# Three of four softmax heads transposed in 32x32 blocks by VectorE and reordered through DRAM

## What was changed

The four tiles of heads 0, 1 and 2 are no longer flipped by TensorE and copied by ScalarE. VectorE transposes each 128x512 tile in 32x32 blocks into a buffer `turned` (two of them, one head each), two slots after the tile. When a head's four tiles are done, the sync engine's queue writes `turned` to a DRAM tensor in four transfers of 32 partitions each, waits for them, and reads the whole head back into `probT` in one transfer, where `head_values` reads it in another order of columns. `head_values` waits for the three reads; VectorE waits for the read of the head two before it on before it refills a `turned` buffer. Head 3 and the dense tiles are flipped as before. The two normalisations (`centre_x1`, `write_out`) move from VectorE to ScalarE as activations with scale and bias, for which GpSimd computes minus mean times inverse deviation. `f2_all` has one buffer in place of two; each head of it is loaded by itself after the last read of that head.

```diff
 LAG_C = LAG_T - 1
+LAG_B = 2
+MOVED = 3
+FIRST_MOVED, END_MOVED = NB, (1 + MOVED) * NB
+Q = 32
+QS = P // Q
 DENSE = 0
...
+        moved = FIRST_MOVED <= s - lag < END_MOVED
+        return [s - lag] if self.has_tile(s - lag) and not moved else []
+
+    def flip_no(self, s):
+
+        if s < NB:
+            return self.flip_base + s
+        return self.flip_base + NB * self.dense + s - END_MOVED
+
+    def block_no(self, s):
+
+        return self.g * (MOVED * NB) + s - FIRST_MOVED
+
+    def moved_unit(self, h):
+
+        return self.g * MOVED + h
 
     def tile(self, s):
 
...
+        blocks_dram = nc.dram_tensor("blocks_dram", [2, QS, Q, NB, QS, P], F32, kind="Internal").ap()
...
+            def load_f2(t, h):
+
+                g, q = t.g, 1 - t.p
+                sp.wait_ge(s_logit, NB * (t.unit(h) + 1))
+                sp.nop(nofuse=True)
+                sp.dma_start(f2_all[:, h, :].rearrange("p (b c) -> p b c", b=NB),
+                             f_dram[q:q + 1, :, h, :].broadcast_to([P, NB, P])).then_inc(s_f2_all[h], 16)
+
+            def move_blocks(t, h):
+
+                unit = t.moved_unit(h)
+                sp.wait_ge(s_blocks, NB * (unit + 1))
+                if due(t.g):
+                    sp.wait_ge(s_value, t.g)
+                sp.nop(nofuse=True)
+                staged = blocks_dram[unit % 2]
+                for a in range(QS):
+                    sp.dma_start(staged[:, :, :, a, :].rearrange("c r j n -> r j c n"),
+                                 turned[unit % 2][a * Q:(a + 1) * Q, :, :].rearrange("r (j c) n -> r j c n", c=QS))\
+                        .then_inc(s_staged, 16)
+                sp.wait_ge(s_staged, 16 * QS * (unit + 1))
+                sp.nop(nofuse=True)
+                sp.dma_start(probT[h][:], staged.rearrange("c r j a n -> (c r) j (a n)")).then_inc(s_moved[h], 16)
...
-                    if t.prev:
-                        sp.wait_ge(s_logit, g * H * NB)
-                        sp.nop(nofuse=True)
-                    for h in range(H):
-                        sp.dma_start(f2_all[q][:, h, :].rearrange("p (b c) -> p b c", b=NB),
-                                     f_dram[q:q + 1, :, h, :].broadcast_to([P, NB, P])).then_inc(s_f2_all[q], 16)
-
-                if g + 2 < GRAPHS:
-                    sp.wait_ge(s_side, (t.side["first_sp1"] if g == 0 else t.before.side["sp1"]) + 1)
-                    sp.nop(nofuse=True)
-                    load_xT(g + 2)
+                    load_f2(t, 0)
+                    load_f2(t, 1)
 
                 if t.heads:
                     if t.prev:
                         sp.wait_ge(s_y, g)
                         sp.nop(nofuse=True)
                     sp.dma_start(x_sb[:], rows(x, g)).then_inc(s_x, 16)
+                if t.next:
+                    load_f2(t, 2)
+                if t.heads:
+                    move_blocks(t, 0)
+                if g + 2 < GRAPHS:
+                    sp.wait_ge(s_side, (t.side["first_sp1"] if g == 0 else t.before.side["sp1"]) + 1)
+                    sp.nop(nofuse=True)
+                    load_xT(g + 2)
+                if t.next:
+                    load_f2(t, 3)
+                if t.heads and MOVED > 1:
+                    move_blocks(t, 1)
                 if t.dense:
                     sp.wait_ge(s_out, g - 1)
                     sp.nop(nofuse=True)
                     sp.dma_start(rows(out, g - 2), out_sb[:]).then_inc(s_stored, 16)
+                if t.heads and MOVED > 2:
+                    move_blocks(t, 2)
...
             def flip_tile(t, s):
-                n = t.tile(s)
-                pe.wait_ge(s_exp, n + 1)
+                n = t.flip_no(s)
+                pe.wait_ge(s_exp, t.tile(s) + 1)
                 if due(n - 1):
                     pe.wait_ge(s_probT, n - 1)
                 elif n == 0:
...
             def head_values(t):
 
                 o = 1 - t.p
-                pe.wait_ge(s_probT, t.tile(-1) + 1)
+                pe.wait_ge(s_probT, t.flip_no(-1) + 1)
+                for h in range(MOVED):
+                    pe.wait_ge(s_moved[h], moves(t.before.moved_unit(h))[1])
                 if due(t.g - 1):
                     pe.wait_ge(s_x1, t.g - 1)
                 for b in range(NB):
                     for h in range(H):
-                        mm = nc.tensor.matmul(headsT[h * D:(h + 1) * D, :], support[o][:, b, h * D:(h + 1) * D],
-                                              probT[h][:, :, b * P:(b + 1) * P],
+                        if h < MOVED:
+                            probs = probT[h][:, b, :].rearrange("p (a i r) -> p i a r", a=QS, i=NB)
+                        else:
+                            probs = probT[h][:, :, b * P:(b + 1) * P]
+                        mm = nc.tensor.matmul(headsT[h * D:(h + 1) * D, :], support[o][:, b, h * D:(h + 1) * D], probs,
                                               start=(b == 0), stop=(b == NB - 1), tile_position=(0, h * D))
                 mm.then_inc(s_value, 1)
...
+            def write_out(graph):
+
+                act.wait_ge(s_rstd2, 2 * (graph + 1))
+                if due(graph):
+                    act.wait_ge(s_stored, 16 * graph)
+                for b in range(NB):
+                    op = nc.scalar.activation(out_sb[:, b, :], y2[:, b, :], ACT.Identity, scale=rstd2[:, b:b + 1],
+                                              bias=centre2[:, b:b + 1])
+                op.then_inc(s_out, 1)
+
+            def centre_x1(t):
+
+                act.wait_ge(s_rstd, 2 * t.g)
+                if t.dense:
+                    act.wait_ge(s_side_read, t.side["o3"] + 1)
+                for b in range(NB):
+                    op = nc.scalar.activation(x1[:, b, :], chain[:, b, :], ACT.Identity, scale=rstd[:, b:b + 1],
+                                              bias=centre[:, b:b + 1])
+                op.then_inc(s_x1, 1)
+
             def exp_tile(t, s):
                 n = t.tile(s)
                 act.wait_ge(s_masked, n + 1)
-                if due(n - RING + 1):
-                    act.wait_ge(s_flip, n - RING + 1)
+                if s >= FIRST_MOVED + NB:
+                    act.wait_ge(s_blocks, t.block_no(s - RING) + 1)
+                elif due(n - RING + 1):
+                    act.wait_ge(s_flip, t.flip_no(s - RING if s < NB or t.dense else s - NB - RING) + 1)
                 if s < NB:
                     i = s - DENSE
                     op = nc.scalar.activation(prob[s % RING][:], neg_h[s % RING][:], ACT.Exp,
...
                 op.then_inc(s_exp, 1)
 
...
+            def flip_blocks(t, s):
+
+                h, i = UNITS[s - s % NB], s % NB
+                unit = t.moved_unit(h)
+                dve.wait_ge(s_exp, t.tile(s) + 1)
+                if i == 0 and due(unit - 1):
+                    of, count = moves(unit - 2)
+                    dve.wait_ge(s_moved[of], count)
+                nc.vector.transpose(out=turned[unit % 2][:, :, i * Q:(i + 1) * Q],
+                                    in_=prob[s % RING][:].rearrange("p (k r) -> p k r", r=Q)).then_inc(s_blocks, 1)
...
+                    if t.heads and FIRST_MOVED <= s - LAG_B < END_MOVED:
+                        flip_blocks(t, s - LAG_B)
...
-            def inverse_std(total, shifted, scale, s_steps, s_shift, done, g):
+            def inverse_std(total, shifted, scale, centre, s_steps, s_shift, done, g):
 
                 pool.wait_ge(s_steps, 2 * g)
                 pool.nop(nofuse=True)
                 nc.gpsimd.tensor_scalar(shifted[:], total[:, :, 1], EPS, None, ALU.add).then_inc(s_shift, 1)
-                pool.wait_ge(s_shift, g)
+                nc.gpsimd.tensor_scalar(centre[:], total[:, :, 0], -1.0, None, ALU.mult).then_inc(s_shift, 1)
+                pool.wait_ge(s_shift, 2 * g - 1)
                 nc.gpsimd.tensor_tensor(scale[:], shifted[:], half[:], ALU.pow).then_inc(done, 1)
+                pool.wait_ge(s_shift, 2 * g)
+                pool.wait_ge(done, 2 * g - 1)
+                pool.nop(nofuse=True)
+                nc.gpsimd.tensor_tensor(centre[:], centre[:], scale[:], ALU.mult).then_inc(done, 1)
```

More of the change, by code:

```diff
@@ L111, in __init__ @@
         self.base = before.base + NB * before.dense + H * NB * before.heads if before else 0
+        self.flip_base = before.flip_base + NB * before.dense + (H - MOVED) * NB * before.heads if before else 0
     def has_tile(self, s):
@@ L123, in due_now @@
             return (SECOND_FLIPS if lag == LAG_T else SECOND_COPIES).get(s, ())
-        return [s - lag] if self.has_tile(s - lag) else []
+        moved = FIRST_MOVED <= s - lag < END_MOVED
[8 more added lines that the diff above has]
+        return self.g * MOVED + h
     def tile(self, s):
@@ L171, in build @@
         wp = sb("wp", [P, 2 * P])
-        uv_row = sb("uv_row", [P, 2, P])
         w_f = sb("w_f", [P, D])
-        bias_rows = sb("bias_rows", [P, 2, P])
         bias_row = sb("bias_row", [P, P])
@@ L194, in build @@
         f_rows = sb("f_rows", [P, P])
```

(37 more changed lines are left out.)

## The program it belongs to

```python
def layer0(x, adj):                       # per graph, 4 heads of 32
    support = (x @ weight) by head
    f1, f2 = support . weight_u, support . weight_v
    w = leaky(f1 + f2)                    # 512 x 512 a head
    masked = w @ adj
    attn = softmax over masked != 0, else 0
    out = attn @ support                  # needs attn with its columns on partitions
    return tanh(out + bias + x @ proj_w.T + proj_b)

def layer1(x, mask):
    v, q, k = relu(x @ Wv.T + bv), relu(x @ Wq.T + bq), relu(x @ Wk.T + bk)
    h = clip(q @ k.T * mask, 0, 9e13) - 9e15 * (1 - mask)
    return softmax(h) @ v

x = layernorm(x + layer0(x, adj))
x = layernorm(x + layer1(x, adj))
```

## Baseline

| | before |
|---|---|
| median of 3 runs | 935.62 us (933.46 to 937.48) |
| the profiled execution, and its span | 934.79 us, 932.9 us |
| TensorE busy | 897.0 us (96%) |
| ScalarE busy | 707.4 us (76%) |
| VectorE busy | 646.5 us (69%) |
| GpSimd busy | 545.1 us (58%) |
| DMA traffic | 47.75 MB, 51 GB/s over the span |
| granted TensorE clock, mean | 0.991 |

### One profiled run, no edit

How to read it: one execution, slowest core, us unless ns; L and a number is a source line. 1 busy time by engine, 2 the same in 40 slices (tenths; PEclk the granted TensorE clock), 3 DMA queues, 4 the chain that set the end, 5 groups by cost and what they waited for, 6 DMA issues and landing times. The chain is left out here.

```text
span 932.9 us, 15962 instructions
## 1 busy us (share of the span) xinstructions
PE 897.0 (96%) x5080; PEld 682.0 (73%) x5080; DVE 646.5 (69%) x1662; ACT 707.4 (76%) x1488; POOL 545.1 (58%) x402
## 2 busy tenths in 40 slices
PE   5989999999999999999999999999999999999975
PEld 2776778686877868777786877868687786877843
DVE  3554777677767768767676777768776776877664
ACT  4867788777878877787877878877787887777643
POOL 3756657574774847467484765757477484746310
PEclk9999999999999999999999999999999999999998
DMA  4223030211312022131211213031132202200000
GB/s 141 43 78 109 6 71 1 79 50 57 72 57 53 19 67 62 58 71 35 62 33 61 68 57 69 3 80 48 57 72 57 62 11 67 50 12 13 12 1 23
DMA packets 63346, 47.75 MB, mean 51 GB/s; under 512 B 2720, under 2 KB 53024, under 8 KB 63264
## 3 DMA queue, kind: packets, MB, share of 16 engines
q1 hardware_dynamic: 62832, 46.15, 19.1%
q10 hardware_dynamic: 432, 0.59, 0.2%
HBM read 41.55 MB, written 5.18 MB: 50 GB/s over the span
## 5 line engine op out<-in xcount | busy, mean ns | idle before, releaser
L399 PE MATMUL score<-adj_r,w_hi 128*128 128x512 f32 x1024 | 313.9, 428 | 4.4 <-POOL w_lo L881 2.4
L881 POOL TENSOR_TENSOR w_lo<-w,w_hi 128x1024 fp32r<-128x1024 f32 x126 | 301.6, 2394 | 10.3
L645 DVE TENSOR_SCALAR zero_pen<-score 128x512 bf16<-128x512 f32 x256 | 175.5, 685 | 164.7 <-PE score L399 164.4
L399 PE MATMUL score<-adj_r,w_lo 128*128 128x512 f32 x1024 | 277.8, 393 | 0.0
L554 ACT ACTIVATE prob<-neg_h,neg_max 128x512 f32<-128x512 f32 x256 | 184.4, 720 | 83.8 <-DVE neg_max L655 81.6
L565 ACT COPY probT<-flip 128x512 f32<-128x512 f32 x320 | 185.1, 579 | 81.0 <-PE flip L418 79.7
L399 PEld LDWEIGHTS score<-adj_r,w_lo 128*128 128x128 f32 x1024 | 192.8, 188 | 44.3
L399 PEld LDWEIGHTS score<-adj_r,w_hi 128*128 128x128 f32 x1024 | 178.5, 189 | 56.6 <-issue 27.1
L418 PEld LDWEIGHTS flip<-ident,prob 128*128 128x128 f32 x1280 | 158.5, 140 | 69.0 <-issue 31.6
L582 ACT ACTIVATE w<-f_all,f,row_scale 128x512 f32<-128x512 f32 x252 | 200.3, 814 | 3.2 <-issue 3.2
L655 DVE CUSTOM_DVE_ANT_0 neg_h<-score,zero_pen 128x512 f32<-128x512 f32 x256 | 177.0, 692 | 34.5 <-DVE zero_pen L645 1.2
(11 more groups left out here) (87 smaller groups left out, 767.7 us busy)
## 6 DMA issues: line engine op xcount, KB each, us to landing
adj_sb<-in_adj SPq DMA_DIRECT2D x15, 1024.0 KB, 5.7
f_all<-f_rows_dram SPq DMA_DIRECT2D x60, 256.0 KB, 9.9
xT_sb<-in_xT SPq DMA_DIRECT2D x16, 256.0 KB, 13.4
x_sb<-in_x SPq DMA_DIRECT2D x16, 256.0 KB, 7.4
out<-out_sb SPq DMA_DIRECT2D x16, 256.0 KB, 2.5
f_rows_dram<-f_rows SPq DMA_DIRECT2D x15, 64.0 KB, 1.5
adj_sb<-in_adj ACTq DMA_DIRECT2D x2, 256.0 KB, 7.2
adj_sb<-in_adj SPq DMA_DIRECT2D x2, 256.0 KB, 8.0
```

Source lines behind the costliest of these rows:

```text
L399: mm = nc.tensor.matmul(score[s % RING][:], part[:, b, i * P:(i + 1) * P], adj_r[t.p][:, b, :], start=(part is w_hi[k] and b == 0), stop=( ...
L645: nc.vector.tensor_scalar(zero_pen[s % 2][:], score[s % RING][:], 0.0, -BIG, ALU.is_equal, ALU.mult).then_inc(s_pen, 1)
L881: nc.gpsimd.tensor_tensor(w_lo[h % 2][:, part, :], w[h % 2][:, part, :], w_hi[h % 2][:, part, :].bitcast(F32), ALU.subtract).then_inc(s_lo, 1)
```

## Timing with the edit

Change in run time: +14.9%.

The changed kernel takes 1074.76 us (median of 4 runs, 1071.37 to 1079.45) against 935.52 us: 1.1492 times the time before, 95% interval 1.1442 to 1.1542. It is 14.9% slower where about 7.5% faster was forecast, and lies outside the range.

The account below looks back on a forecast made before the run. The prediction took TensorE's work to set the time in steady state: 935.6 - 115 + 24 + 24 + 5 = about 874 us, lowered to 865 us because the waits overlap in part, range 828 to 930.

Parts of the forecast that it names:

- TensorE's gain: TensorE: 12 of a graph's 20 tile flips removed at 0.60 us each, 7.2 us a graph, 115 us in 16 graphs.
- VectorE: 24 us forecast: VectorE: waits from its twelve added block flips a graph, put at 1.5 us a graph, added to the time as 24 us.
- little slack is left: VectorE: busy time rises from 40.2 to about 44.5 us of a period that could be 48.3, so waits will show.
- The way through DRAM: 24 us forecast for its waits: Moved heads' DRAM transfers: at least 12 to 16 us in series, about the time available; stalls 1.5 us a graph, 24 us.
- The other deadline: VectorE's buffer reuse: head 0 must be moved through DRAM between slots 9 and 14 to free its buffer.
- The 5 us forecast for the end: End of the kernel: about 5 us more stalls where the last graphs drain.
- The way to slower that the forecast named: DRAM moves: slow 512-byte pieces, some 7 us longer a head, both deadlines missed, about 1040 us; chance of slower 0.15.

## Review

### Why the forecast of a faster kernel was wrong

The main cause: the work taken off TensorE came back as time in which TensorE stands still, by two ways, each dearer than the gain of 40 us: waiting behind VectorE, 72 us, and waiting for the heads to come back from DRAM, 81 us with the lower clock that follows. Built up one part at a time, from 935.5 us:

- Without the twelve tile flips, and with almost nothing in their place, the kernel took 895.2 us: a gain of 40 us.
- With VectorE's full block flips added, still without DRAM, it took 967.4 us: 72 us more.
- With the writes and reads added, but TensorE not waiting for them, it took 993.6 us: 26 us more, about 21 of them while the pipeline fills.
- With TensorE waiting for them, the changed kernel takes 1074.8 us: 81 us more, the largest part.

The parts depend on each other: with the DRAM path whole, cutting the flips to a sixteenth gave back only 29 us (1046.1 us), because the head slots became shorter and the wait for DRAM longer.

**TensorE's gain: 115 us forecast, 40 measured.** The forecast took 0.60 us a tile, the busy time of the group of flips. The next product overlaps its end, as the trace before shows (start us, us):

```profile
446.46 0.60 PE L418 MATMUL flip<-ident,prob 128*128 128x128 f32 x4
446.89 1.02 PE L407 MATMUL score<-kT,qT 128*128 128x512 f32 x2
```

So a tile holds TensorE for 0.43 us, 83 us in all. Without the flips TensorE's waits rise from 0.2 to 2.3 us a graph, some 33 us: small products of several kinds use one PSUM bank in turn, and the next must wait until VectorE or ScalarE has read the last, a wait that the flips had covered. The other 10 us were not traced.

**VectorE: 24 us forecast, 72 measured.** The price of a flip was right (0.70 us against 0.685). What failed is the step "little slack is left", with waits put at 1.5 us a graph, which averaged VectorE over the whole period. All twelve flips fall in the slots of the heads. There a tile takes VectorE 2.03 us (from one flip at 443.56 us to the next at 445.59) before any of its other work, while the eight products of a score tile take TensorE 1.82 us (488.94 to 490.76 us in the changed kernel):

```profile
488.94 1.08 PE L459 MATMUL score<-adj_r,w_hi 128*128 128x512 f32 x4
...
490.76 1.06 PE L533 MATMUL side<-wp,xT_sb 128*128 128x256 f32 x4
```

So VectorE sets the pace there, and its slack lies in other slots, where it waits for TensorE. Without any DRAM, the stretch from the first flip of a graph to the last is 31.0 us with full flips and 26.2 with flips of a sixteenth: 4.9 us more, and the whole period of a graph grew by 5.0. The growth shows as TensorE's waits for that one bank, whose readers follow the masks and flips on VectorE in order: 2.3 us a graph with the small flips, 7.0 with the full ones. Putting the flip at the end of the slot changed the time by 0.8% only.

**The way through DRAM: 24 us forecast for its waits, 81 measured for TensorE's wait and the lower clock after it.** The forecast put the transfers of a head at 12 to 16 us and said that there is about as much time. In one graph they took 13.9 us, from the first write's issue to the landing of the read, so that size was right. What it left out is the queue: the first write of the last moved head is issued only 3.1 us after its last flip, because the queue still waits for the writes of the head before it and then issues that head's read and the output store. That makes 17 us from the last flip to the landing, against 13.4 until TensorE needs the data. TensorE waits 3.7 us a graph where the forecast had 1.5, 55.3 us over the whole trace:

```profile
PE headsT L496 <- DMA probT<-blocks_dram: 55.3, 15, 4.9
```

The other deadline, that VectorE needs an emptied buffer `turned` for the next head but one, is met in the steady part (0.1 us in 600 us). VectorE waits for it once each for 10.6 and 6.1 us in the first 200 us and for 3.6 us after 800 us. The 5 us forecast for the end came out at 3: from the last head transpose to the end of the span it is 38.0 us, against 34.8 before. The 21 us at the start stood in no term of the forecast.

**The clock, which the forecast left out.** In the graph followed here, after the 3.6 us without work the granted clock is 0.50, the lower of its two levels (1.2 GHz), and `head_values`, the product that uses the flipped heads, takes 6.46 us instead of 3.64. With six needless products in the wait the clock stayed at 1.00 and the kernel took 1048.6 us, 26 us less. This and the 55.3 us of waiting add up to the 81 us. The Trainium skill, "TensorE: Matmul & The Clock Gate", Part 1, says that the clock gate drops TensorE from 2.4 to 1.2 GHz when it has been idle and that activity lifts it again; the trace agrees, with 0.50 behind the wait and 1.00 again from 470 us.

The way to slower that the forecast named, both DRAM deadlines missed in every graph for about 1040 us, had half of the mechanism: in the steady part one deadline is missed, the clock falls behind it, and VectorE makes up the rest. That 1040 lies near the 1074.8 measured is partly luck.

Still open: why a write of 32 partitions takes 0.9 to 1.4 us to issue in the steady part where the output store of the same size takes 0.40, whether another queue for the writes would meet the deadline, whether a second bank for the small products would take away their waits, and what the moved normalisations and the single `f2_all` are worth by themselves. None of these was tried.

### What to carry to other kernels

Weigh work that moves to another engine against that engine's load in the slots where the work lands: here an engine that was 69% busy over the whole span set the pace in twelve slots. Take the worth of a removed matmul from start to start of its neighbours, and look for short waits that it used to cover. A transfer chain with a deadline is the time from the last producer to the landing, with all that the same queue does between, and a wait of TensorE costs more than its length when the clock falls behind it.

### What the runs showed of the hardware

- Issuing four writes of 256 KB from 32 partitions each held the sync queue for 3.8 to 5.6 us between 200 and 800 us (5.55 in the graph shown, 1.4 us each); the store of 256 KB from 128 partitions ahead of them took 0.40 us.
- A VectorE transpose of 128x512 float32 in 32x32 blocks takes 701 ns, as long as another 128x512 pass (692 ns for the masking). The Trainium skill, "VectorE: DVE Perf Modes", The three transpose paths, says that VectorE transposes 32x32 blocks only; no run here tries more, and this kernel puts the blocks in order on the way through DRAM.
- The DRAM traffic went from 51 to 138 GB/s over the span. With TensorE not waiting for it, it did not lengthen the step between graphs: 57.79 us with it (159 GB/s between 200 and 700 us) and 57.89 without (52 GB/s).
